# Operand places in a serial softmax scan: reciprocal to PSUM, score to SBUF, and one coefficient operation that writes two columns

### Which function is being tuned?

```python
def step(buf, q_i):                                   # buf: the last 64 values
    ki = concatenate([buf, zeros((B, 1, D))], axis=1)
    scores = einsum('bwd,d->bw', q_i[:, None, :] * ki, w2_w) + w2_b[0]
    alpha = softmax(scores, axis=1)
    v_i = einsum('bwd,bw->bd', ki, alpha)
    return concatenate([buf[:, 1:, :], v_i[:, None, :]], axis=1), v_i
_, vs = scan(step, init_buf, qs)                      # 448 steps
v_local = concatenate([feature[:, :W, :], transpose(vs, (1, 0, 2))], axis=1)
y = layer_norm(tanh(v_local) * feature + feature)
...                                                   # then attention with gated experts, and a feed-forward layer
```

### Which lines change?

The reciprocal is computed first and written to the step's PSUM bank, and the score goes to SBUF; the key reads them in exchanged places. `coeffs` gets a second plane: one `tensor_tensor` multiplies the pair (raw coefficient, 1.0) by the reciprocal and writes the kept coefficient and a copy of the reciprocal in SBUF. ScalarE's column operation takes its scale from there, and waits for that operation as well.

```diff
-        coeffs = early("coeffs", [KEYS, 2, KEYS])
+        coeffs = early("coeffs", [KEYS, 2, 2, KEYS])
-        rz_row = early("rz_row", [KEYS, 4])
-        raw = early("raw", [KEYS, 4])
+        raw = early("raw", [KEYS, 4, 2])
+        score = early("score", [KEYS, 2])
-        score = [b[:, KEYS + 1:KEYS + 2] for b in step_banks]
+        rz_row = [b[:, KEYS + 1:KEYS + 2] for b in step_banks]
+            nc.gpsimd.memset(raw[:], 1.0).then_inc(s["consts"], 1)
...
                 act.wait_ge(s["col_mm"], n + 1)
+                act.wait_ge(s["c_kept"], n + 1)
+                c = column_of(n)
                 nc.scalar.activation(key_block(m)[:, u, after(u):], column_bank[:, 0:ROWS - after(u)], ACT.Identity,
-                                     scale=rz_row[:, n % 4:n % 4 + 1]).then_inc(s["col_ready"], 1)
+                                     scale=coeffs[:, m % 2, 1, c:c + 1]).then_inc(s["col_ready"], 1)
...
                 dve.wait_ge(s["e_ready"], n + 1)
-                rz, raw_n = rz_row[:, n % 4:n % 4 + 1], raw[:, n % 4:n % 4 + 1]
+                rz, raw_n = rz_row[b], raw[:, n % 4, 0:1]
+                scored = own.count(nc.vector.reciprocal(rz, z_row[b]))
                 e = by_slot(e_row[b])
                 if n + 1 < STEPS:
-                    own.count(nc.vector.tensor_tensor_reduce(
-                        by_slot(terms[:, 0, :]), row(m, u + 1), e, 1.0, 0.0, ALU.mult, ALU.add, score[b]))
-                scored = own.count(nc.vector.reciprocal(rz, z_row[b]))
+                    scored = own.count(nc.vector.tensor_tensor_reduce(
+                        by_slot(terms[:, 0, :]), row(m, u + 1), e, 1.0, 0.0, ALU.mult, ALU.add, score[:, b:b + 1]))
...
-                    nc.vector.scalar_tensor_tensor(key_block(m)[:, u, u + 1:u + 2], score[b], rz,
+                    nc.vector.scalar_tensor_tensor(key_block(m)[:, u, u + 1:u + 2], rz, score[:, b:b + 1],
                                                    shift[:, 1 - b:2 - b], ALU.mult, ALU.max).then_inc(s["max_ready"], 1)
...
                 dve.wait_ge(s["c_ready"], n + 1)
-                nc.vector.tensor_scalar(coeffs[:, m % 2, c:c + 1], raw_n, rz, None, ALU.mult)\
+                nc.vector.tensor_tensor(coeffs[:, m % 2, :, c], raw[:, n % 4, :], rz.to_broadcast([KEYS, 2]), ALU.mult)\
                     .then_inc(s["c_kept"], 1)
```

More of the change, by code:

```diff
@@ L348, in row, with column_of @@
             return two[:, :, 0:(TILE - 1) * ROWS + 1:ROWS]
+        def column_of(n):
+            return (FIRST + n // TILE) % 2 * TILE + n % TILE
         def after(u):
@@ L383, in _ @@
             nc.gpsimd.memset(qT[:, S:], 0.0).then_inc(s["q_padded"], 1)
-            pool.wait_ge(s["consts"], 9)
+            pool.wait_ge(s["consts"], 10)
             def rstd(n, tiles=slice(0, ST)):
@@ L406, in prepare @@
                     pool.wait_ge(s["vT_mm"], k - 1)
-                copy(coeffs[:, m % 2, :], ident[0:KEYS, 0:KEYS]).then_inc(s["c_reset"], 1)
+                copy(coeffs[:, m % 2, 0, :], ident[0:KEYS, 0:KEYS]).then_inc(s["c_reset"], 1)
                 nc.gpsimd.memset(key_block(m)[:, :, 0:TILE], FAR).then_inc(s["far_filled"], 1)
@@ L970, in shift_of @@
                     shift[:, n % 2:n % 2 + 1])
-            def column_of(n):
-                return (FIRST + n // TILE) % 2 * TILE + n % TILE
             def step(n):
@@ L991, in step @@
                     dve.wait_ge(s["c_kept"], n)
-                nc.vector.tensor_tensor_reduce(terms[:, 1, :], coeffs[:, m % 2, :], e_row[b], 1.0, 0.0,
+                nc.vector.tensor_tensor_reduce(terms[:, 1, :], coeffs[:, m % 2, 0, :], e_row[b], 1.0, 0.0,
                                                ALU.mult, ALU.add, raw_n).then_inc(s["c_ready"], 1)
@@ L1345, in next_values @@
                 pe.wait_ge(s["c_kept"], (m - FIRST + 1) * TILE)
-                nc.tensor.matmul(bank[7][0:KEYS, 0:ROWS], coeffs[:, m % 2, :], base_scores[:, m % 2, TILE:],
+                nc.tensor.matmul(bank[7][0:KEYS, 0:ROWS], coeffs[:, m % 2, 0, :], base_scores[:, m % 2, TILE:],
                                  start=False, stop=True).then_inc(s["base_mm"], 1)
@@ L1368, in column @@
                 nc.tensor.matmul(column_bank[:, 0:ROWS - after(u)],
-                                 raw[:, n % 4:n % 4 + 1].to_broadcast([KEYS, KEYS]),
+                                 raw[:, n % 4, 0:1].to_broadcast([KEYS, KEYS]),
                                  base_scores[:, m % 2, after(u):ROWS], start=True, stop=True).then_inc(s["col_mm"], 1)
@@ L1375, in values_by_feature @@
                 pe.wait_ge(s["tok_ready"], k + 1)
-                nc.tensor.matmul(bank[6][:, 0:TILE], base_tok[:, m % 2, :], coeffs[:, m % 2, slot(m)],
+                nc.tensor.matmul(bank[6][:, 0:TILE], base_tok[:, m % 2, :], coeffs[:, m % 2, 0, slot(m)],
                                  start=True, stop=True).then_inc(s["vT_mm"], 1)
@@ L1468, in _ @@
             last.then_inc(s["prev_mm"], 1)
-            pe.wait_ge(s["consts"], 9)
+            pe.wait_ge(s["consts"], 10)
             pe.wait_ge(s["q_padded"], 1)
```

### Where does the old version spend its time?

One profiled execution on the slowest core, in us unless ns is written; L12 is line 12 of the kernel. 1 busy time (PEld: TensorE's weight loads), 2 busy tenths in 40 slices (PEclk: granted clock), 3 DMA queues, 4 the chain that ended last, 5 costly groups with the idle time before them and its releaser, 6 DMA issues.

```text
span 733.3 us, 17725 instructions; the slowest of 8 cores (732.2 to 733.3 us)
## 1 busy us (share of the span) xinstructions
PE 596.4 (81%) x3991; PEld 476.2 (65%) x3991; DVE 668.0 (91%) x5456; ACT 508.3 (69%) x2194; POOL 312.8 (43%) x589
## 2 busy tenths in 40 slices
PE   4455556888885688988568898769999999999996
PEld 2343334666663466666346666558999999998986
DVE  2899999999999999999999999968888888888866
ACT  2788777777777777777777777734775775675742
POOL 2444453757663255775435577417224224225001
PEclk9999999999999999999999999988999999999998
DMA  4122217000000000000000000000000000000000
GB/s 105 37 67 73 59 30 245 1 3 1 2 2 2 2 1 2 2 2 2 1 2 2 2 2 1 2 1 0 2 1 1 1 1 2 1 1 1 2 1 15
DMA packets 5815, 12.50 MB, mean 17 GB/s; under 512 B 976, under 2 KB 2640, under 8 KB 5584
## 3 DMA queue, kind: packets, MB, share of 16 engines
q1 hardware_dynamic: 5712, 11.37, 5.7%
HBM read 11.10 MB, written 0.26 MB: 15 GB/s over the span
## 4 chain that ended last, share of the span: by engine, by line
DVE 59%; PE 34%; POOL 3%; issue 2%; ACT 1%; DMA 0%; POOLq 0%; DVEq 0%; ACTq 0%
DVE k_scores L997 10%; DVE terms L1005 10%; DVE terms L984 10%; PE bank L1275 9%; PE bank L1578 7%; DVE coeffs L1010 7%; DVE terms L968 7%; PE bank L1605 6%; DVE bank L984 4%; DVE rz_row L986 3%; DVE terms L992 3%; PE bank L1618 2%; PE bank L1619 2%; PE bank L1436 2%; PE bank L1532 2%
## 5 line engine op out<-in xcount | busy, mean ns | idle before, releaser
L1368 PE MATMUL bank<-base_scores,raw 32*32 32x31 f32 (+15 forms) x896 | 131.4, 231 | 102.2 <-DVE raw L992 87.8
L708 ACT ACTIVATE bank<-k_scores,shift 32x32 f32<-32x32 f32 x448 | 139.9, 312 | 83.4 <-DVE k_scores L997 62.2
L1368 PEld LDWEIGHTS bank<-base_scores,raw 32*32 32x32 f32 x896 | 79.1, 135 | 177.1 <-DVE raw L992 160.5
L715 ACT ACTIVATE k_scores<-bank,rz_row 32x31 f32<-32x31 f32 (+1 forms) x448 | 116.9, 261 | 13.4 <-PE bank L1368 8.4
L1005 DVE CUSTOM_DVE_ANT_0 terms<-k_scores,bank,rz_row 32x32 f32<-32x32 f32 x446 | 111.3, 250 | 0.6 <-ACT k_scores L715 0.4
L997 DVE SCALAR_TENSOR_TENSOR k_scores<-bank,rz_row,shift 32x1 f32<-32x1 f32 x447 | 92.1, 206 | 0.0
L984 DVE CUSTOM_DVE_ANT_0 terms<-k_scores,bank 32x32 f32<-32x32 f32 x447 | 88.3, 198 | 0.4 <-ACT bank L708 0.4
L1010 DVE TENSOR_SCALAR coeffs<-raw,rz_row 32x1 f32<-32x1 f32 x448 | 88.3, 197 | 0.1
L968 DVE CUSTOM_DVE_ANT_0 terms<-k_scores,bank 32x32 f32<-32x32 f32 x447 | 84.7, 189 | 0.0
L986 DVE RECIPROCAL rz_row<-bank 32x1 f32<-32x1 f32 x448 | 83.7, 187 | 0.3 <-ACT bank L708 0.3
L445 POOL TENSOR_TENSOR vm<-vm 128x256 f32<-128x256 f32 (+1 forms) x32 | 19.2, 599 | 132.6 <-DVE vm L1108 131.4
(11 more groups left out here) (253 smaller groups left out, 1738.2 us busy)
## 6 DMA issues: line engine op xcount, KB each, us to landing
wraw<-in_wsplit SPq DMA_DIRECT2D x21, 256.0 KB, 2.8
wo<-in_wo SPq DMA_DIRECT2D x1, 4096.0 KB, 16.6
rows<-in_rows SPq DMA_DIRECT2D x1, 320.0 KB, 5.6
xs<-in_x SPq DMA_DIRECT2D x1, 256.0 KB, 3.1
w<-in_w SPq DMA_DIRECT2D x1, 256.0 KB, 5.8
out<-probs SPq DMA_DIRECT2D x2, 128.0 KB, 1.8
attn_rows<-in_attn_rows SPq DMA_DIRECT2D x1, 128.0 KB, 4.3
wsel<-in_wsel SPq DMA_DIRECT2D x1, 128.0 KB, 4.3
```

The costliest lines, as they stand in the source:

```text
L708: nc.scalar.activation(by_slot(e_row[n % 2]), row(m, u), ACT.Exp, bias=shift[:, n % 2:n % 2 + 1], scale=-1.0, accum_out=z_row[n % 2]).then ...
L715: nc.scalar.activation(key_block(m)[:, u, after(u):], column_bank[:, 0:ROWS - after(u)], ACT.Identity, scale=rz_row[:, n % 4:n % 4 + 1]).t ...
L1368: nc.tensor.matmul(column_bank[:, 0:ROWS - after(u)], raw[:, n % 4:n % 4 + 1].to_broadcast([KEYS, KEYS]), base_scores[:, m % 2, after(u):R ...
```

### How long did it take before?

| | |
|---|---|
| time, median of 3 runs | 735.21 us (735.18 to 735.29) |
| time of the profiled execution | 735.13 us |
| its span, slowest core | 733.3 us |
| VectorE busy | 668.0 us (91%) |
| TensorE busy | 596.4 us (81%) |
| ScalarE busy | 508.3 us (69%) |
| VectorE busy, 250 to 350 us | 99.94 of 100 us |
| ScalarE busy, 250 to 350 us | 77.92 of 100 us |
| chain that ended last, by engine | DVE 59%, PE 34%, POOL 3% |

### What was expected?

The prediction took the latency loop of key, exponential, score and reciprocal, key to bound the scan. A gain of 0.03 us in 448 steps, 13 us, less 3 us where something else binds, gave 725 us, range 716 to 741.

### Faster or slower?

New time over old: 0.9779, so faster.

| | before | after |
|---|---|---|
| time, median | 735.19 us (734.95 to 735.29, 4 runs) | 718.89 us (718.57 to 719.25, 4 runs) |
| ratio to before | | 0.9779, 95% interval 0.9762 to 0.9796 |
| span, slowest core | 733.3 us | 716.9 us |
| first to last key of the scan | 21.2 to 472.8 us | 21.0 to 456.3 us |
| from the last key to the end of the span | 260.5 us | 260.6 us |

The change takes off 16.3 us, all of it in the scan; what follows the last key lasts as long as before. The next fence is the timeline of VectorE in one quiet step after the change, the counterpart of the earlier trace rows (start us, duration us, engine, line, operation).

The account below looks back on a forecast made before the run.

Parts of the forecast that it names:

- the loop: In each scan step, key, exponential, score and reciprocal, key bind by latency; VectorE itself has about 0.06 us of slack.
- The shortened path: From a step's first VectorE operation to its key: 0.36 us before, 0.33 after, a gain of 0.03 us a step.
- What is taken off where something else binds: Steps with a further VectorE operation or a late column from TensorE don't give the gain: 3 us off, an estimate.
- the late column: In some scan steps the column arrives late from TensorE and binds instead; one of two reasons for the 3 us.
- ScalarE's new wait for the coefficient: ScalarE's column operation waits for the coefficient, which ends about with the exponential's sum: a few hundredths, off the path.
- The way to slower that was named: Reciprocal as PSUM operand in second score and coefficient's operation: 0.06 us a step slower, about 762 us; chance of slower 0.21.

### Why was the prediction right in its mechanism and short in its sum?

**The main cause, stated outright.** The change took 735.19 us to 718.89 us because the key of each scan step starts 0.31 us after the step's first VectorE operation instead of 0.36, and the exponential, and with it the next step, waits for the key. The median step fell from 0.996 to 0.946 us; 446 such steps make 22.3 us, of which 6 were given back where TensorE's column comes late. Three more kernels, with the order alone, the places alone, and the new order with both results in SBUF, bear this out: over all five the path from first operation to key ran from 0.309 to 0.365 us and the quiet step, the median one, from 0.946 to 1.006 us, with 0.636 to 0.641 us between them each time.

**That the loop bounds the scan, and not VectorE's work.** The prediction read it from VectorE, which was 91% busy and yet let some 0.06 us pass ahead of a step without starting anything. This held: before and after, the median step starts 0.03 us after the exponentials' sum has ended. With the reciprocal first and both results in SBUF, and the coefficient's operation at its old 197 ns, the undisturbed step was 0.950 us; so the shorter coefficient (141 ns) and the reciprocal in PSUM gave 0.004 us a step at most.

**The shortened path, forecast as 0.36 to 0.33 us: mis-sized.** The prediction summed 0.08 us to the reduction, 0.14 to its accumulator read, 0.07 for the read into SBUF and 0.04 for the semaphore. The trace after shows 0.08, 0.12, 0.07 and 0.04, which is 0.31. The 0.14 came from a reduction that was the first operation behind the wait (199 ns each); as the second it takes 179 ns and hands over 0.02 us sooner. So the gain was 0.05 us a step and not 0.03. The semaphore's 0.04 is not alone there: the key now starts together with the read of the raw coefficient, the operation ahead of it on VectorE, in 446 of 447 steps, so the engine's own order binds within 0.002 us of the semaphore.

**The cause of the gain.** The full gain needs the order and the places together. With the order alone the time was 738.46 us, 3 us more than before, since the key then waited for a read into PSUM of 128 ns. With the places alone, the score in SBUF and the reciprocal in PSUM but the old order, it was 726.84 us, half of the gain, since the key waited for the reciprocal to end. Only with the new order and the score in SBUF does the last result come from the 71 ns read.

**What is taken off where something else binds: 3 us forecast, 6 measured.** The prediction named the late column, and this is it. Before, the second score started late in 18 steps, 1.9 us in sum; after, in 45 steps, 8.0 us; the difference is the whole of what was given back. With one of three products of TensorE's groups between the steps left out in both kernels, the change was worth 20.9 us (733.84 to 712.95) instead of 16.3. The two errors, 22.3 for 13 us and 6 for 3, had opposite effects, and the time came out at 718.89 us, 6 us below the forecast of 725. That they cancelled in part is luck: with the step's gain as it was and only 3 us taken off, the time would have been 716 us, the lower end of the range.

**ScalarE's new wait for the coefficient: right.** The prediction held it to be off the path, at the price of a few hundredths of a microsecond. It moves the column by 0.011 us in most steps, and without it, with the column's scaling left out too, the time is 718.99 us, the same.

**The way to slower that was named: wrong in its size.** The reciprocal as a PSUM operand was priced at 0.06 us in the second score, as much as a read into PSUM takes longer than one into SBUF; the score went from 250 to 255 ns, 0.005 us. The coefficient's operation, priced at another 0.06 us, became 56 ns shorter, though it is now another kind of operation (two tensors in place of a tensor and a scalar), so the operand's own price there was not measured.

**What the prediction didn't see.** It took the places for a matter of latency alone. The reciprocal in PSUM isn't faster in the loop; it keeps the key at one SBUF tensor. With the new order and score, reciprocal and shift all in SBUF the kernel took 770.65 us: 96 of 447 keys were held, up to 2141 ns, 56 us in sum, and each of the 96 ended 7 to 15 ns after a GpSimd operation. With the score alone put back into PSUM (738.46 us) no key took over 208 ns. By the Trainium skill, page "SBUF — State Buffer", section "Who interferes with whom", two SBUF inputs on VectorE contend with GpSimd's reads of SBUF; this trace agrees. The rest of the change, the coefficient's operation that also writes the reciprocal, supplies ScalarE with a copy in SBUF; whether ScalarE could as well have read the reciprocal from PSUM was not tried.

### What carries over to other kernels?

In a serial loop on one engine, look at which result the next engine waits for, and order the operations so that the result written fastest comes last; try the order and the places together, as each alone misleads: here the order alone cost 3 us, the places alone gained 8, and both gained 16. Before a tiny operation on such a path gets both tensors from SBUF, see whether GpSimd works beside it. The median step hides the held ones, so look at the longest instruction of the group too. When a loop gets shorter, the batches of other engines placed into its gaps do not, and those about as long as a step start to show.

### What did the runs show of the hardware beyond expectation?

- The read of VectorE's accumulator takes 71 ns into SBUF and 128 to 129 ns into PSUM. The raw coefficient's read into SBUF took 105 ns where it came close behind a read into PSUM (in the kernel with the order alone).
- The reciprocal of one PSUM column took 153 ns into SBUF and 163 ns into PSUM as the first operation behind the wait, so its destination made only 10 ns. Right behind the score's accumulator read it took 187 ns into SBUF, where that read went into PSUM, and 158 ns into PSUM, where it went into SBUF.
- A reduction with accumulator took 197 to 199 ns as the first operation behind the wait and 179 ns as the second. Why is open.
- A 32x1 `scalar_tensor_tensor` with both tensors in SBUF took 202 to 207 ns with GpSimd idle, and up to 2141 ns with GpSimd at work. With one tensor in PSUM and the scalar in SBUF it took 201 to 208 ns, with GpSimd at work or idle.
